# A graph-attention layer with LayerNorm on one core: who normalises the first five windows, and the order of roots and statistics in the last block

**Profiler page.** One profiled execution on the slowest core, in us unless ns is written; L12 is line 12 of the kernel. 1 busy time (PEld: TensorE's weight loads), 2 busy tenths in 40 slices (PEclk: granted clock), 3 DMA queues, 4 the chain that ended last, 5 costly groups with the idle time before them and its releaser, 6 DMA issues.

```text
span 704.7 us, 13102 instructions
## 1 busy us (share of the span) xinstructions
PE 551.8 (78%) x2833; PEld 397.1 (56%) x2833; DVE 509.9 (72%) x1426; ACT 368.7 (52%) x1244; POOL 405.8 (58%) x457
## 2 busy tenths in 40 slices
PE   9999999993387777778788787777778687787761
PEld 6989999992255455545455454455555454554440
DVE  7956231112479879878899887987888898888885
ACT  5544445544035464535655455453645446454795
POOL 0000100004777777777777777777777777777585
PEclk9999999996569999989999999999999999999996
DMA  8178869955757775767667676677667677664114
GB/s 242 39 291 332 299 232 331 362 239 147 194 141 193 190 190 161 197 182 191 192 167 195 189 199 172 176 190 191 183 170 195 193 191 195 176 179 123 40 39 144
DMA packets 76227, 134.84 MB, mean 191 GB/s; under 512 B 43752, under 2 KB 50957, under 8 KB 72978
## 3 DMA queue, kind: packets, MB, share of 16 engines
q1 hardware_dynamic: 56180, 77.07, 34.1%
q0 software_dynamic: 19120, 55.38, 30.1%
q10 hardware_dynamic: 848, 1.54, 0.6%
HBM read 100.84 MB, written 33.11 MB: 190 GB/s over the span
## 4 chain that ended last, share of the span: by engine, by line
POOL 29%; PE 28%; issue 24%; DVE 8%; DMA 4%; ACT 4%; POOLq 1%; DVEq 1%; ACTq 0%; SPq 0%
POOL G L565 28%; PE psH L634 17%; PE psH L797 5%; PE psE L634 4%; DMA G<-table,idx 3%; DVE M L1428 3%; DVE ohT L1338 1%; POOLq L561 1%; ACT xres L959 1%; DVE accW L1447 1%; DMA Wf<-in_WT 1%; DVE msd L1348 1%; PE psX L744 1%; PE psE L754 1%; POOL accW L577 0%
## 5 line engine op out<-in xcount | busy, mean ns | idle before, releaser
L565 POOL DMA_INDIRECT G<-table,idx x391 | 372.3, 952 | 203.1 <-issue 114.6
L797 PE MATMUL psH<-M,onehot 128*128 128x264 f32 x880 | 253.0, 417 | 70.1 <-DVE M L1428 68.6
L797 PEld LDWEIGHTS psH<-M,onehot 128*128 128x128 f32 x880 | 162.6, 199 | 120.1 <-issue 52.9
L914 ACT ACTIVATE apart<-iota_f,negslot 128x128 f32<-128x128 f32 x440 | 151.9, 392 | 6.6 <-DMA table<-hbuf 2.9
L1428 DVE TENSOR_TENSOR M<-G,psH 128x528 f32<-128x528 f32 x220 | 151.5, 696 | 0.6 <-PE psH L788 0.6
L1447 DVE TENSOR_TENSOR accW<-psH,accW 128x264 f32 x220 | 94.5, 430 | 31.3 <-PE psH L797 23.9
L922 ACT ACTIVATE onehot<-apart 128x256 f32<-128x256 f32 x220 | 88.1, 400 | 3.5 <-PE psH L797 3.5
L954 ACT COPY ssx<-G 128x16 f32 x220 | 29.8, 204 | 105.0 <-POOLq L556 87.9
L744 PE MATMUL psX<-ohT,sdw 128*64 128x256 bf16 x660 | 63.0, 298 | 17.9 <-DMA sdw<-sdst_d 12.9
L867 ACT COPY hbuf<-psH 128x448 f32<-128x448 f32 x88 | 47.1, 535 | 52.2 <-PE psH L634 52.1
L634 PE MATMUL psH<-WSl,xh 128*128 128x448 f32 x192 | 70.7, 368 | 0.1
(11 more groups left out here) (206 smaller groups left out, 572.2 us busy)
## 6 DMA issues: line engine op xcount, KB each, us to landing
table<-hbuf SPq DMA_DIRECT2D x22, 1088.0 KB, 5.7
drow<-dst_d SPq DMA_DIRECT2D x22, 640.0 KB, 6.4
sdw<-sdst_d SPq DMA_DIRECT2D x220, 48.0 KB
typ<-typ_d SPq DMA_DIRECT2D x44, 160.0 KB
G<-table,idx POOLq DMA_INDIRECT x391
msk<-mask_d SPq DMA_DIRECT2D x22, 160.0 KB
xres<-in_x SPq DMA_DIRECT2D x6, 512.0 KB
xf<-in_xT SPq DMA_DIRECT2D x4, 640.0 KB, 6.3
```

The costliest lines, as they stand in the source:

```text
L565: nc.gpsimd.indirect_dma_start(G[:, g % RING, t, :], None, table, bass.IndirectOffsetOnAxis(ap=idx[:, g, t:t + 1], axis=0)).then_inc(gath[ ...
L797: mm = nc.tensor.matmul(psP[s % 2][:, 0:ROW], onehot[:, s % HOTS, t, :], M[:, s % MSGS, t, :], start=t == 0, stop=t == T - 1)
L914: a_ = nc.scalar.activation(apart[:, s % 2, t, :], iota_f[:, :], ACT.Abs, bias=negslot[:, s, t:t + 1])
```

**Timings so far.**

| | us |
|---|---|
| median of 3 runs | 708.24 (707.4 to 708.87) |
| profiled execution, own time | 706.42 |
| its span | 704.7 |
| mean granted clock of TensorE | 0.94 |
| PE, DVE, ACT, POOL busy | 551.8, 509.9, 368.7, 405.8 |

**Computes.**

```python
h_all = jnp.einsum('nf,rof->rno', x, W).reshape(r, n, h, d)
h_src = h_all[edge_type, src]
h_dst = h_all[edge_type, dst]
scores = jnp.einsum('ehd,hd->eh', h_src, attn_src) + jnp.einsum('ehd,hd->eh', h_dst, attn_dst)
scores = jnp.where(scores > 0, scores, NEG_SLOPE * scores)
amax = jnp.maximum(jax.ops.segment_max(scores, dst, num_segments=n), 0.0)
w = jnp.exp(scores - amax[dst])
w = w / (jax.ops.segment_sum(w, dst, num_segments=n) + 1e-12)[dst]
out = jax.ops.segment_sum(h_src * w[..., None], dst, num_segments=n)
return _layernorm(x + out.reshape(n, h * d))       # over the 256 features, eps 1e-5
```

**Change tried.** Windows 0 to 4, which VectorE normalised one at a time in the last block, are normalised by GpSimd: two ahead of its last three confirmations, three behind them. GpSimd's second part is split behind its third window, and `roots(2)` is formed ahead of `normalise(5)`. ScalarE takes the statistics of these windows behind the copies of the last scores. Window 20's statistics go from ScalarE to VectorE, and ScalarE's late statistics stand behind the third output piece.

```diff
--- before.py
+++ after.py
@@ -63,10 +63,10 @@
 OUTS = [(0, 5), (5, 4), (9, 5), (14, 4)]
 BY_ACT, BY_DVE = (18, 3), (21, 4)
 ACT_STATS = 12
-OWN = PARTS[0][1]
+OWN = 0
 CLOCK = 5
 ACT_PARTS = [(0, 2), (2, 3), (3, 5), (5, 9), (9, 12)]
-LATER = (18, 21)
+LATER = (18, 20)
 PARTED = 2 * ACT_STATS + len(ACT_PARTS)
 CHAIN, LATE, SOON = 6, 8, 2
 assert LANES * 2 == GROUPS and NB * B == STEPS and FULL == LANES - 1 and OP * OT == OE and OE * OG == E
@@ -595,18 +595,20 @@
                 pool.wait_ge(pow_steps, 3 * c + 3)
                 nc.gpsimd.tensor_tensor(shift[:, ws], nmean[:, ws], rstd[:, ws], ALU.mult).then_inc(dev_made, 1)
 
+            normalise(0, 0, SOON)
             for g in range(GROUPS - BEHIND, GROUPS):
                 arrived(g)
-            normalise(1, 0, SOON)
+            normalise(0, SOON, PARTS[0][1])
+            normalise(1, 0, SOON + 1)
             pool.wait_ge(consts, 6)
             roots(0)
-            normalise(1, SOON, PARTS[1][1])
+            normalise(1, SOON + 1, PARTS[1][1])
             normalise(2)
             normalise(3)
             normalise(4)
             roots(1)
+            roots(2)
             normalise(5)
-            roots(2)
             roots(3)
             pool.wait_ge(dev_made, len(OUTS))
             for w in range(OUTS[3][0], OUTS[3][0] + OUTS[3][1]):
@@ -963,7 +965,6 @@
             def act_statistics(c):
 
                 w0, w1 = ACT_PARTS[c]
-                act.wait_ge(y_dve, 2 * min(w1, OWN))
                 if w1 > OWN:
                     act.wait_ge(ysum_made, w1 - OWN)
                 act.wait_ge(oht, (NB - 1) * B)
@@ -1004,19 +1005,21 @@
             for b in range(NB + 1):
                 for i in range(B):
                     if b < NB:
-                        if b == NB - 1 and i in (3, 4):
-                            act_statistics(i - 3)
                         if i == 4:
                             scores_of(b, 0, 6)
                         if i == 5:
                             scores_of(b, 6, B)
                         if b == NB - 1 and i == 5:
-                            act_statistics(2)
+                            act_statistics(0)
                         if i == 6:
                             keep_logits(b)
+                        if b == NB - 1 and i == 6:
+                            act_statistics(1)
                         if b == NB - 1 and i == 9:
                             act.wait_ge(dev_made, 1)
                             finish(*OUTS[0])
+                        if b == NB - 1 and i == 7:
+                            act_statistics(2)
                         if i == 9:
                             weights(b)
                     if b >= 1:
@@ -1035,9 +1038,9 @@
             nc.scalar.activation(dev[:, 0:1], epsc[:, :], ACT.Sqrt)
             act.wait_ge(dev_made, 2)
             finish(*OUTS[1])
-            late_statistics()
             act.wait_ge(dev_made, 3)
             finish(*OUTS[2])
+            late_statistics()
             act.wait_ge(part_made, PARTED + 2 * (LATER[1] - LATER[0]) + 1)
             act.wait_ge(mv_made, WINDOWS - ACT_STATS - LATER[1] + LATER[0])
             nc.scalar.activation(dev[:, FINAL:WINDOWS], mv[:, FINAL:WINDOWS, 1], ACT.Sqrt, bias=epsc[:, 0:1]).then_inc(sqrt_made, 1)
@@ -1455,7 +1458,9 @@
             def statistics(w0, n):
 
                 done = w0 + n - ACT_STATS - (LATER[1] - LATER[0] if w0 >= LATER[1] else 0)
-                dve.wait_ge(*((ysum_made, w0 + n - OWN) if w0 < LATER[0] else (y_dve, 2 * OWN + 4)))
+                dve.wait_ge(ysum_made, min(w0 + n, PARTS[6][0]) - OWN)
+                if w0 >= LATER[1]:
+                    dve.wait_ge(y_dve, 2 * OWN + 4)
                 for w in range(w0, w0 + n):
                     v.bn_stats(st[:, w, :], xres[:, w, :]).then_inc(stats_made, 1)
                 dve.wait_ge(stats_made, done)
@@ -1534,8 +1539,6 @@
                         message((b - 1) * B)
                     if b == NB - 1 and i == 1:
                         inverse(0)
-                    if b == NB - 1 and 1 <= i <= OWN:
-                        normalise(i - 1, 1, 0, 2 * i - 2)
                     if b == NB - 1 and i in (5, 9):
                         inverse(i // 4)
             slopes(NB - 1)
@@ -1557,7 +1560,7 @@
             merge(STEPS - 1)
             inverse(7)
             normalise(*PARTS[7], 7, 2 * OWN + 2)
-            statistics(21, 4)
+            statistics(LATER[1], WINDOWS - LATER[1])
             deviations(FINAL, WINDOWS)
             dve.wait_ge(shift_made, 1)
             for w in range(BY_DVE[0], WINDOWS):
```

**Estimate beforehand.** The prediction took a chain through ScalarE to set the end, with the exponential unmoved. It summed 708.24 + 0 + 0.8 (TensorE's clock) = 709.0 us, range 707.2 to 710.7.

**Outcome.** The kernel needs nearly the same time, 0.18% more.

| | before | changed |
|---|---|---|
| median, us | 707.41 (15 runs) | 708.86 (15 runs) |
| ratio | | 1.0018, interval 1.0009 to 1.0026 |
| profiled execution, own time | 706.42 | 709.52 |
| its span | 704.7 | 707.8 |

The changed kernel is slower by 0.18%, about 1.3 us (0.6 to 1.8). The medians come from runs side by side; 708.24 us, the figure ahead of the prediction, was a median of three.

The account below looks back on a forecast made before the run.

Parts of the forecast that it names:

- within 0.2%: Whole kernel: time within 0.2% of before, chance 0.46; faster by over 0.2% had 0.18, slower by over 0.2% 0.36.
- The exponential would not move: Last block, ScalarE: 13.1 us of work left after the confirmation at 659.0, plus 0.4 for roots; exponential at 672.5, as before.
- GpSimd's last confirmation would come later: GpSimd does two windows first, 1.19 + 1.32 us; last confirmation at about 658.9, scores about 4 us earlier, dif near 668.
- A longer gap would cost 0.8 us of clock: TensorE's gap before the last block's first sums grows from about 2 to 5 or 6 us; slow sums cost 0.8 us.
- The tail would be even, 0 to 0.3 us: Tail: GpSimd's sums 18 to 20 end at about 692.6, not 689.2; both sides meet at the root near 695.4 as before.

**Why the prediction was right in its time, and where its steps missed.**

The main cause of the measured result, 0.18% slower with an interval of 0.09 to 0.26%, is that the time won ahead of the last block's exponential stops at ScalarE, while two new costs stand behind it: more of the first sums of messages at TensorE's half clock, 0.84 us between the two traces and 0.7 us between the means of five, and in the tail VectorE and GpSimd getting in each other's way, 0.83 us. Behind ScalarE's last square root the changed kernel's trace was 0.50 us shorter, so that the traces differ by 1.17 us. The forecast was 709.0 us, "within 0.2%" as the likeliest case; measured were 708.86 us and 1.3 us over the kernel before, where the sum had 0.8. That 709.0 came so close is in part luck: the kernel before, put at 708.24, measured 707.41, which more than makes up for the 0.5 us by which the forecast loss was too small, and that loss had nothing for the tail.

**The exponential would not move: held.** The forecast was that ScalarE gets its scores early but has 13 us of statistics, masks and output scaling left, and must wait 0.4 us for the roots. It waited 0.39 us. The difference that the exponential is taken of (dif) was ready 2.1 to 2.4 us earlier, depending on the moment it is counted from. The exponential started 15.70 to 15.78 us after the last gather in the five traces with the new head (the first five windows on GpSimd), against 16.24, 15.46 and 15.47 in the three with the old one. The means are 15.74 and 15.72. Counted from the exponential of the block before, the three old ones agree within 0.01 us, at 24.23 to 24.24, and the new ones lie at 23.54 to 24.30, mean 24.00. So about 0.2 us was won there, of the 2 us and more won at dif.

**GpSimd's last confirmation would come later: right, but less late.** Forecast were the last scores at 659.0, 2.7 us after the last gather; they started 2.22 us after it. dif was forecast near 668, 3.4 us early, and came 2.4 us early by the same count. It didn't matter, since ScalarE's list was longer. One piece of the lost 1 us is a VectorE operation over 8 x 20 values that took 1.78 us while GpSimd added, and 0.17 us in the kernel before, where no addition of GpSimd ran beside it:

```profile
666.30 1.95 POOL L581 TENSOR_TENSOR xres<-accW,xres 128x256 f32<-128x256 f32 x3
...
666.50 1.78 DVE L1382 TENSOR_TENSOR LR<-opn,links 8x20 f32<-8x20 f32 x1
```

**A longer gap would cost 0.8 us of clock: right in size, incomplete in cause.** TensorE's idle time ahead of the weights grew from 1.86 to 3.25 us (2.4 and 2.5 in the two other traces with the new head and as many matmuls that only keep the engine busy), not to 5 or 6, because dif came later than forecast and the five such matmuls ran partly at half clock, in an earlier dip (2.76 instead of 2.05 us). The granted clock fell to 0.50, which of its two levels (1.2 and 2.4 GHz) is the lower, at about 673.6, after 2.1 us of idle time, and stayed there for 6.8 us. Before, it fell at 675.4, after the first sum, for 3.4 us. From the first message to the fourth merge it took 8.31 us instead of 7.47. With 12 instead of 5 of them the changed kernel took 708.20 us, 0.9 less by the ratios to before. The Trainium skill ("TensorE: Matmul & The Clock Gate", Part 1: The HAM clock gate) says that the array's clock is halved for an idle engine and released by activity; the changed kernel's trace agrees, 0.50 from the gap on and 1.00 again at 680.4, in the third sum. In the kernel before the fall came later than that suggests, when the engine had been at work again for 1.76 of the last 2.46 us.

What the step did not see is that the kernel before pays the same kind of price. With 9 instead of 5 of those matmuls and nothing else changed it became 0.21% faster (interval 0.10 to 0.32%). So the change did not create the dip. It made it longer: with 5 such matmuls it lasted 6.8 us in all three traces with the new head and 3.4 us in both with the old one. Nor does filling the gap make the clock sure: two kernels with the same head and the same 12 matmuls had the fourth merge at 7.50 us, with a dip, and at 6.47 us, without.

**The tail would be even, 0 to 0.3 us: this step missed.** The prediction moved GpSimd's last sums behind the roots and let both sides "meet at the root near 695.4 as before". It kept every operation at its old length and looked only at whether the sums end in time for the fifth window of statistics. They then ran at the same time as VectorE's normalisation of windows 21 and 22. VectorE's two passes went from 0.68 + 0.69 to 1.16 + 1.05 us, 0.84 in all, and GpSimd's additions from 1.96 to 2.85. From the fourth merge to the last root it took 15.22 us instead of 14.39, where the sum of the forecast had 0 for the tail.

With the old order of roots, sums and late statistics put back in the changed kernel, and window 20's statistics back on ScalarE, this is 14.38 us again and the time 708.22 us, 1.0009 of before. With window 20's statistics left on VectorE and only the order put back, it is 14.38 us too, so that the fifth window alone costs nothing. It only uses up about 0.45 us that VectorE had to spare, so that the overlap shows in full. With the new tail alone in the kernel before it is 15.11 us, and the time 1.0007 of before. The rows carry this argument: 1.0009 and 1.0007 both have intervals that hold 1. The Trainium skill ("SBUF — State Buffer", Who interferes with whom) says that a VectorE instruction with two SBUF inputs contends with a GpSimd instruction that reads SBUF, and calls the port pair that they share an exclusive lock. The rows agree: the slowed operations are additions and products of two SBUF tiles, while a message, which reads one input from PSUM, takes 0.69 us beside GpSimd's additions and 0.70 us without.

**What stays open.** The head alone (the first five windows on GpSimd) costs 0.09% with the tail put back, and 0.11% as the changed kernel less the new tail alone; that fits 0.7 us of clock. But with the extra matmuls in both kernels the head still measured 0.9993 against 0.9979. Each of these differences is about as large as its uncertainty, and in those two traces, both at full clock in the first sums, the new head ends 0.4 us later counted from the last gather (47.03 against 46.64 us), 0.2 us counted from the exponential of the block before (55.60 against 55.40). Whether the clock was full in the untraced runs isn't known. The 2.22 us by which the last gather ended later in the changed kernel's trace were not traced to a cause either; most of it stood before the change acts. Nor was the stretch behind the last square root, 8.58 to 9.39 us in the eight traces, whose difference of 0.50 us hides part of the two costs.

**What to carry to other kernels.**

Work that is taken off one engine pays only up to the next engine's list: add up what the receiver still has to do between its new start and its handover before counting the gain. When an operation is moved in time, look at what runs beside it in its new place: here GpSimd additions put beside VectorE operations on two SBUF tiles cost both engines 0.8 to 0.9 us, although neither waited on the other by a semaphore. And before TensorE's clock is booked to a change, run the control: the kernel before with its own gap filled was 0.21% faster.

**What the runs showed of the hardware.**

A VectorE operation that is tiny can take longer than a large one: 8 x 20 values took 1.78 us beside three GpSimd additions, which take 0.65 us each, and it ended with the third (668.28 against 668.25), so it was held for more than one of them; without additions beside it, it took 0.17 us. The granted clock's dip on the first sums lasted 3.4 us in three of the eight traces, 6.8 us in three and was absent in two. In the two traces of the old head with 5 matmuls to keep the engine busy it idled for 1.5 and 1.9 us ahead of the weights and a dip of 3.4 us followed; with 9 such matmuls none did. The place of the dip relative to the same work moved by more than a microsecond between traces whose head is the same (4th merge 7.47 and 7.99 us after the first message), so that one trace alone does not price it.
